# Graph attention followed by two graph layers: all three remainders between the layers on VectorE, with new engine orders

## What was changed

The remainder of chunk 0 in unit W, for the full groups and for the halves of the closing turn, moves from GpSimd to VectorE, so GpSimd has no unit W any more, and the two semaphores for the remainders become one that counts to three. The lists of units of all engines are replaced in the opening, the middle and the closing; each holds the same work in another order. The diff below is cut: it shows the middle lists of TensorE, ScalarE and of GpSimd with the queue, and the code of unit W; left out are VectorE's middle list, all opening and closing lists, and the same edits for the halves.

```diff
 def middle_tensor():
 
     return [
-        (0, ("K", 0)), (-1, ("N", 1, 0)), (-1, ("N", 1, 1)), (0, ("T", 0)), (-1, ("N", 1, 2)), (-1, ("N", 1, 3)),
-        (0, ("T", 1)), (0, ("T", 2)), (0, ("T", 3)), (-1, ("N", 1, 4)), (0, ("K", 1)), (0, ("V", 0)),
+        (0, ("K", 0)), (-1, ("N", 1, 0)), (-1, ("N", 1, 1)), (0, ("T", 0)), (-1, ("N", 1, 2)), (0, ("T", 1)),
+        (-1, ("N", 1, 3)), (0, ("T", 2)), (0, ("T", 3)), (-1, ("N", 1, 4)), (0, ("K", 1)), (0, ("V", 0)),
         (-1, ("N", 1, 5)), (0, ("O", 0)), (0, ("T", 4)), (-1, ("H", 1, 0)), (-1, ("U", 1, 0)), (0, ("T", 5)),
-        (0, ("T", 6)), (0, ("T", 7)), (-1, ("H", 1, 1)), (0, ("K", 2)), (0, ("V", 1)), (-1, ("H", 1, 2)),
-        (-1, ("U", 1, 1)), (0, ("T", 8)), (-1, ("H", 1, 3)), (0, ("T", 9)), (0, ("O", 1)), (-1, ("C", 1, 0)),
-        (0, ("T", 10)), (0, ("T", 11)), (-1, ("C", 1, 1)), (0, ("V", 2)), (-1, ("C", 1, 2)), (0, ("O", 2)),
-        (1, ("A", 0)), (1, ("A", 1)), (1, ("A", 2)), (0, ("D", 0)), (0, ("D", 1)), (-1, ("C", 1, 3)), (0, ("D", 2)),
+        (0, ("T", 6)), (0, ("T", 7)), (-1, ("H", 1, 1)), (0, ("K", 2)), (0, ("V", 1)), (-1, ("U", 1, 1)),
+        (0, ("O", 1)), (0, ("T", 8)), (-1, ("H", 1, 2)), (-1, ("H", 1, 3)), (0, ("T", 9)), (0, ("T", 10)),
+        (0, ("T", 11)), (-1, ("C", 1, 0)), (-1, ("C", 1, 1)), (0, ("V", 2)), (-1, ("C", 1, 2)), (0, ("O", 2)),
+        (-1, ("C", 1, 3)), (1, ("A", 0)), (1, ("A", 1)), (1, ("A", 2)), (0, ("D", 0)), (0, ("D", 1)), (0, ("D", 2)),
         (0, ("N", 0, 0)), (0, ("N", 0, 1)), (0, ("N", 0, 2)), (0, ("N", 0, 3)), (0, ("N", 0, 4)), (0, ("N", 0, 5)),
-        (1, ("B", 0)), (0, ("H", 0, 0)), (0, ("H", 0, 1)), (1, ("B", 1)), (0, ("H", 0, 2)), (0, ("U", 0, 0)),
-        (0, ("H", 0, 3)), (0, ("U", 0, 1)), (0, ("C", 0, 0)), (0, ("C", 0, 1)), (1, ("B", 2)), (0, ("C", 0, 2)),
-        (0, ("C", 0, 3)), (1, ("A", 3)), (1, ("A", 4)), (1, ("B", 3)), (0, ("W", 0)), (0, ("W", 1)), (0, ("W", 2)),
+        (1, ("B", 0)), (0, ("H", 0, 0)), (0, ("H", 0, 1)), (0, ("U", 0, 0)), (0, ("H", 0, 2)), (0, ("H", 0, 3)),
+        (0, ("U", 0, 1)), (0, ("C", 0, 0)), (0, ("C", 0, 1)), (1, ("B", 1)), (0, ("C", 0, 2)), (0, ("C", 0, 3)),
+        (1, ("A", 3)), (1, ("A", 4)), (1, ("B", 2)), (0, ("W", 0)), (0, ("W", 1)), (0, ("W", 2)), (1, ("B", 3)),
         (1, ("A", 5)),
...
 def middle_scalar():
 
     return [
-        (0, ("Q", 0)), (-1, ("N", 1, 0)), (0, ("Q", 1)), (-1, ("N", 1, 1)), (0, ("Q", 2)), (-1, ("N", 1, 2)),
-        (0, ("Q", 3)), (0, ("T", 0)), (-1, ("N", 1, 3)), (0, ("T", 1)), (0, ("T", 2)), (0, ("T", 3)), (1, ("P", 0)),
-        (-1, ("N", 1, 4)), (1, ("P", 1)), (1, ("P", 2)), (0, ("O", 0)), (0, ("Q", 4)), (-1, ("N", 1, 5)),
-        (0, ("Q", 5)), (0, ("Q", 6)), (0, ("Q", 7)), (0, ("T", 4)), (0, ("T", 5)), (0, ("T", 6)), (0, ("T", 7)),
-        (-1, ("E", 1, 0)), (0, ("O", 1)), (0, ("Q", 8)), (0, ("Q", 9)), (0, ("Q", 10)), (0, ("T", 8)),
-        (0, ("Q", 11)), (0, ("T", 9)), (0, ("T", 10)), (0, ("T", 11)), (-1, ("C", 1, 0)), (-1, ("E", 1, 1)),
-        (-1, ("C", 1, 1)), (0, ("O", 2)), (1, ("A", 0)), (-1, ("C", 1, 2)), (0, ("D", 0)), (0, ("D", 1)),
-        (-1, ("C", 1, 3)), (0, ("D", 2)), (0, ("N", 0, 0)), (0, ("N", 0, 1)), (0, ("N", 0, 2)), (0, ("N", 0, 3)),
-        (0, ("N", 0, 4)), (0, ("N", 0, 5)), (0, ("E", 0, 0)), (1, ("A", 1)), (0, ("C", 0, 0)), (0, ("C", 0, 1)),
-        (0, ("E", 0, 1)), (1, ("A", 2)), (0, ("C", 0, 2)), (0, ("C", 0, 3)), (1, ("A", 3)), (0, ("W", 0)),
-        (1, ("A", 4)), (0, ("W", 1)), (0, ("W", 2)), (1, ("A", 5)),
+        (1, ("P", 0)), (0, ("Q", 0)), (-1, ("N", 1, 0)), (0, ("Q", 1)), (-1, ("N", 1, 1)), (0, ("Q", 2)),
+        (-1, ("N", 1, 2)), (0, ("Q", 3)), (0, ("T", 0)), (0, ("T", 1)), (0, ("T", 2)), (0, ("T", 3)),
+        (-1, ("N", 1, 3)), (-1, ("N", 1, 4)), (1, ("P", 1)), (1, ("P", 2)), (0, ("O", 0)), (0, ("Q", 4)),
+        (-1, ("N", 1, 5)), (0, ("Q", 5)), (0, ("Q", 6)), (0, ("Q", 7)), (0, ("T", 4)), (0, ("T", 5)), (0, ("T", 6)),
+        (0, ("T", 7)), (-1, ("E", 1, 0)), (0, ("O", 1)), (0, ("Q", 8)), (0, ("Q", 9)), (0, ("Q", 10)),
+        (0, ("Q", 11)), (0, ("T", 8)), (0, ("T", 9)), (0, ("T", 10)), (0, ("T", 11)), (-1, ("E", 1, 1)),
+        (-1, ("C", 1, 0)), (-1, ("C", 1, 1)), (0, ("O", 2)), (-1, ("C", 1, 2)), (-1, ("C", 1, 3)), (1, ("A", 0)),
+        (0, ("D", 0)), (0, ("D", 1)), (0, ("D", 2)), (1, ("A", 1)), (0, ("N", 0, 0)), (0, ("N", 0, 1)),
+        (0, ("N", 0, 2)), (0, ("N", 0, 3)), (0, ("N", 0, 4)), (1, ("A", 2)), (0, ("N", 0, 5)), (0, ("E", 0, 0)),
+        (0, ("C", 0, 0)), (0, ("E", 0, 1)), (0, ("C", 0, 1)), (0, ("C", 0, 2)), (0, ("C", 0, 3)), (0, ("W", 0)),
+        (0, ("W", 1)), (1, ("A", 3)), (0, ("W", 2)), (1, ("A", 4)), (1, ("A", 5)),
     ]
...
 def middle_others():
 
     return [
-        (0, ("O", 0)), (1, ("P", 0)), (0, ("I", "xn")), (1, ("P", 1)), (1, ("P", 2)), (0, ("O", 1)), (0, ("O", 2)),
-        (1, ("I", "xT")), (0, ("X", 0)), (-1, ("F", 0)), (0, ("R", 0)), (-1, ("F", 10)), (0, ("Y", 0)),
-        (0, ("I", "adjT")), (0, ("W", 0)), (0, ("W", 1)), (-1, ("I", "x1")), (1, ("I", "adj")), (0, ("W", 2)),
-        (0, ("I", "keep")), (-1, ("I", "store")),
+        (0, ("O", 0)), (0, ("I", "xn")), (1, ("I", "xT")), (1, ("P", 0)), (1, ("P", 1)), (0, ("I", "adjT")),
+        (-1, ("I", "x1")), (-1, ("I", "store")), (1, ("I", "adj")), (1, ("P", 2)), (0, ("I", "keep")),
+        (0, ("O", 1)), (0, ("O", 2)), (0, ("X", 0)), (-1, ("F", 0)), (0, ("R", 0)), (-1, ("F", 10)), (0, ("Y", 0)),
     ]
...
@@ -686,11 +676,6 @@
                                       base=0, pattern=[[0, GB], [-1, N]], channel_multiplier=1).then_inc(tri_ok, 1)
                     eng.affine_select(out=tri[:, :, 1, :], in_=adj[:, :, :], compare_op=ALU.is_gt, fill=0.0,
                                       base=0, pattern=[[0, GB], [1, N]], channel_multiplier=-1).then_inc(tri_ok, 1)
-                elif u == ("W", 0):
-
-                    eng.wait_ge(h1_hi_ok, h * DC + 1)
-                    eng.tensor_tensor(hT_lo[:, 0, :], x_pr[:, 0, :], hT_hi[:, 0, :].bitcast(F32),
-                                      ALU.subtract).then_inc(h1_lo0_ok, 1)
                 elif u == ("Y", 0):
...
@@ -923,10 +908,9 @@
                     eng.wait_ge(half_hl_mm[p], 2)
                     eng.wait_ge(half_u_mm[p], 1)
                     eng.tensor_copy(hT_hi[:, c, cols], x_pr[:, c, cols]).then_inc(half_h1_hi[p], 1)
-                    if c > 0:
-                        eng.wait_ge(half_h1_hi[p], c + 1)
-                        eng.tensor_tensor(hT_lo[:, c, cols], x_pr[:, c, cols], hT_hi[:, c, cols].bitcast(F32),
-                                          ALU.subtract).then_inc(half_h1_lo12[p], 1)
+                    eng.wait_ge(half_h1_hi[p], c + 1)
+                    eng.tensor_tensor(hT_lo[:, c, cols], x_pr[:, c, cols], hT_hi[:, c, cols].bitcast(F32),
+                                      ALU.subtract).then_inc(half_h1_lo[p], 1)
                 elif u[0] == "f":
                     p, step = u[1:]
                     if step == 0:
...
@@ -1126,10 +1107,9 @@
                     eng.wait_ge(hl_mm, h * (L * GB) + GB)
                     eng.wait_ge(u_mm, h * (2 * L) + 2)
                     eng.tensor_copy(hT_hi[:, c, :], x_pr[:, c, :]).then_inc(h1_hi_ok, 1)
-                    if c > 0:
-                        eng.wait_ge(h1_hi_ok, h * DC + c + 1)
-                        eng.tensor_tensor(hT_lo[:, c, :], x_pr[:, c, :], hT_hi[:, c, :].bitcast(F32),
-                                          ALU.subtract).then_inc(h1_lo12_ok, 1)
+                    eng.wait_ge(h1_hi_ok, h * DC + c + 1)
+                    eng.tensor_tensor(hT_lo[:, c, :], x_pr[:, c, :], hT_hi[:, c, :].bitcast(F32),
+                                      ALU.subtract).then_inc(h1_lo_ok, 1)
 
...
@@ -1419,10 +1397,8 @@
 
                         if l == 0:
                             eng.wait_ge(x1T_lo_ok, h * DC + c + 1)
-                        elif c == 0:
-                            eng.wait_ge(h1_lo0_ok, h + 1)
                         else:
-                            eng.wait_ge(h1_lo12_ok, h * 2 + c)
+                            eng.wait_ge(h1_lo_ok, h * DC + c + 1)
 
                     cols = slice(m * P, (m + 1) * P)
                     split_product(n_banks[k % 2][:, :],
```

More of the change, by code:

```diff
@@ L428, in graph_blocks @@
         h1_hi_ok = sem("h1_hi_ok")
-        h1_lo0_ok = sem("h1_lo0_ok")
-        h1_lo12_ok = sem("h1_lo12_ok")
+        h1_lo_ok = sem("h1_lo_ok")
         fa_ok = sem("fa_ok")
@@ L443, in graph_blocks @@
             for n in ("n_mm", "n_hi", "n_lo", "hl_mm", "hl_sb", "u_mm", "u_sb", "ut", "ue", "e"))
-        half_c_mm, half_c_sb, half_st, half_mv, half_sc, half_sd, half_y, half_yT, half_h1, half_h1_hi, half_h1_lo0, half_h1_lo12 = (
+        half_c_mm, half_c_sb, half_st, half_mv, half_sc, half_sd, half_y, half_yT, half_h1, half_h1_hi, half_h1_lo = (
             [sem(f"half_{n}{p}") for p in range(2)]
```

(23 more changed lines are left out.)

## What the kernel has to compute

```python
def _L0_gnn_ref(input_graph, adj, Wq, bq, Wk, bk, Wv, bv, beta):
    q, k, v = (_split_heads(input_graph @ W + b) for W, b in ((Wq, bq), (Wk, bk), (Wv, bv)))
    scores = jnp.einsum('bhqd,bhkd->bhqk', q, k) / jnp.sqrt(HD) + beta * adj_e
    scores = jnp.where(adj_e > 0, scores, -9000000000000000.0)
    out = jnp.einsum('bhqk,bhkd->bhqd', jax.nn.softmax(scores, axis=-1), v)
...
def _L1_gnn_ref(hidden_state, adj, W_left, W_right, W_lin, b_lin, ln_a, ln_b):
    for l in range(2):
        m_left, m_right = h @ W_left[l].T, h @ W_right[l].T
        u_left, u_right = h @ m_left.T / temper, h @ m_right.T / temper
        u = u_left * triu(adj, 0) + u_right * triu(adj, 1).T
        delta_exp_u = jnp.exp(u) * adj
        attention = delta_exp_u / (jnp.sum(delta_exp_u, axis=2, keepdims=True) + 1e-10)
        ctx = attention @ (h @ W_lin[l].T + b_lin[l])
        h = jax.nn.relu(_layer_norm(ctx, ln_a[l], ln_b[l]))
x = _layernorm(x + _L0_gnn_ref(...)); x = _layernorm(x + _L1_gnn_ref(x, ...))
```

## Where the time went without the edit

| | before |
|---|---|
| median of 3 executions | 1481.36 us (1480.36 to 1483.7) |
| profiled execution: time, span | 1481.52 us, 1479.8 us |
| TensorE (PE) busy | 1428.1 us, 97% of the span |
| VectorE (DVE) busy | 1110.9 us, 75% |
| ScalarE (ACT) busy | 764.0 us, 52% |
| GpSimd (POOL) busy | 245.0 us, 17% |
| mean granted TensorE clock | 0.989 |

### One profiled run, no edit

The page is one execution under the profiler, slowest core; times in us unless marked ns, Lnnn a source line. Parts: engine busy times, 40 slices in busy tenths (PEclk is TensorE's granted clock), DMA queues, the critical chain, the costliest instruction groups (busy, mean ns, idle before and its releaser), DMA issues.

```text
span 1479.8 us, 30278 instructions
## 1 busy us (share of the span) xinstructions
PE 1428.1 (97%) x10252; PEld 1211.6 (82%) x10252; DVE 1110.9 (75%) x2442; ACT 764.0 (52%) x2422; POOL 245.0 (17%) x225
## 2 busy tenths in 40 slices
PE   7998999999999999999999999999999999999896
PEld 6787887888888888888888888888888888878795
DVE  6575677777786777777777787777767877777787
ACT  6582274472835628265382744628265282744631
POOL 3212011021110201102021210211102011120110
PEclk9999999999999999999999999999999999999998
DMA  6111201101011020201102011010111202011000
GB/s 202 61 38 44 79 23 59 64 28 71 21 57 64 28 92 0 84 36 57 64 28 71 21 57 64 28 71 21 57 64 44 77 10 89 21 57 43 30 22 22
DMA packets 27397, 76.51 MB, mean 52 GB/s; under 512 B 2784, under 2 KB 15072, under 8 KB 27360
## 3 DMA queue, kind: packets, MB, share of 16 engines
q1 hardware_dynamic: 27360, 76.04, 14.8%
HBM read 51.65 MB, written 24.38 MB: 51 GB/s over the span
## 4 chain that ended last, share of the span: by engine, by line
PE 72%; DVE 9%; issue 8%; ACT 6%; POOL 3%; ACTq 0%; DMA 0%; DVEq 0%; POOLq 0%; SPq 0%
PE bank_n L1217 37%; PE bank_s L1217 11%; PE bank_u L1460 8%; PE bank_s L1364 4%; PE bank_n L1470 4%; PE bank_s L1357 2%; ACT pr L778 2%; PE bank_o L1377 2%; DVE xn L1061 1%; POOL xn L670 1%; DVE hT_hi L1128 1%; PE bank_o L1385 1%; POOL rs L677 1%; DVE pr L1029 1%; DVE nmax L1034 1%
## 5 line engine op out<-in xcount | busy, mean ns | idle before, releaser
L778 ACT ACTIVATE pr<-pr,nmax 128x128 f32<-128x128 f32 x768 | 297.4, 392 | 58.4 <-DVE nmax L1034 55.7
L1217 PE MATMUL bank_n<-hT_hi,w_hi 128*128 128x512 f32 (+1 forms) x576 | 234.8, 408 | 12.7 <-DVE nT_lo L1072 7.0
L1217 PE MATMUL bank_n<-hT_hi,w_lo 128*128 128x512 f32 (+1 forms) x576 | 224.9, 390 | 0.0
L1217 PE MATMUL bank_n<-hT_lo,w_hi 128*128 128x512 f32 (+1 forms) x576 | 224.8, 390 | 0.0
L1072 DVE TENSOR_TENSOR nT_lo<-bank_n,nT_hi 128x512 fp32r<-128x512 f32 x180 | 123.8, 688 | 91.3 <-ACT nT_hi L808 91.0
L808 ACT ACTIVATE nT_hi<-bank_n 128x512 fp32r<-128x512 f32 x180 | 106.4, 593 | 149.1 <-PE bank_n L1217 146.9
L1029 DVE SCALAR_TENSOR_TENSOR pr<-bank_s,bias 128x512 f32<-128x512 f32 x192 | 131.5, 685 | 60.6 <-PE bank_s L1357 54.5
L1217 PEld LDWEIGHTS bank_n<-hT_hi,w_hi 128*128 128x128 f32 x576 | 108.8, 189 | 51.2 <-DVE nT_lo L1072 10.5
L778 ACT ACTIVATION_READ_ACCUMULATOR pr<-pr,nmax 128x1 f32 x768 | 146.2, 190 | 0.0
L670 POOL TENSOR_TENSOR xn<-xn,oT 128x512 f32<-128x512 f32 x48 | 61.9, 1290 | 495.2 <-DVE oT L1043 495.2
L1034 DVE TENSOR_REDUCE nmax<-pr 128x4 f32<-128x512 f32 x192 | 131.8, 686 | 6.6
(11 more groups left out here) (197 smaller groups left out, 3201.1 us busy)
## 6 DMA issues: line engine op xcount, KB each, us to landing
xn<-xn_in SPq DMA_DIRECT2D x16, 768.0 KB, 5.0
cs<-xT_in SPq DMA_DIRECT2D x15, 768.0 KB, 4.4
out_dram<-xn SPq DMA_DIRECT2D x15, 768.0 KB, 4.1
pr<-out_dram SPq DMA_DIRECT2D x15, 768.0 KB, 4.3
out_dram<-cs SPq DMA_DIRECT2D x15, 768.0 KB, 4.2
adj<-adj_in SPq DMA_DIRECT2D x16, 256.0 KB, 2.9
adjT<-adjT_in SPq DMA_DIRECT2D x16, 256.0 KB, 2.6
hl<-wl_in SPq DMA_DIRECT2D x2, 576.0 KB, 4.7
```

The lines of the kernel that those rows point to most:

```text
L778: last = eng.activation(pr[:, q % 3, b, :], pr[:, q % 3, b, :], ACT.Exp, bias=nmax[:, q % 3, b:b + 1], accum_out=rsum[:, c, b, j:j + 1])
L1217: last = eng.matmul(out, a(c), b(c), start=(c == 0 and n == 0), stop=(c == DC - 1 and n == 2))
```

## A guess before measuring

The prediction took TensorE to bound the kernel where the change acts. It counted 0.45 us in each of 13 turns, 6 us, less 1.5 us for other moves, and forecast 1477 us, range 1467 to 1489 us.

## Timing with the edit

New time over old: 0.9945, so faster.

The changed kernel takes 1474.05 us (median of five executions, 1472.92 to 1474.89) against 1482.1 us for the kernel before in the same comparison: a ratio of 0.9945, 95% interval 0.9931 to 0.996, so about 8 us or 0.55% faster. The profiled executions have spans of 1473.2 and 1479.8 us.

The account below looks back on a forecast made before the run.

Parts of the forecast that it names:

- the sign of the forecast: Whole kernel: faster by over 0.2%, chance 0.48; within 0.2% had 0.25, slower by over 0.2% had 0.27.
- the forecast chain: Turn boundary: VectorE finishes casts and remainders at about 823.3, so scores, exponentials and first nT_lo come 0.4 to 0.5 us sooner.
- 1.5 us off: Whole kernel: 1.5 us deducted from the gain for what the other moves spoil.
- The term for a turn: Turn boundary: TensorE waits less for nT_lo, 0.45 us in each of 13 turns, 6 us in all.
- The closing, at which I counted nothing: Closing turn: no gain or loss counted.
- The bound by idle time: Middle turns: TensorE busy 1077.4 of 1090 us, so new orders win back at most 12.6 us, about 1 a turn.
- the cast of 1.04 us: Turn boundary: VectorE's cast beside GpSimd's 1.30 us remainder takes 1.04 against 0.42 us, read as the engines slowing each other.
- the strongest way to slower: Start of ScalarE's turn: if the next xT load comes 1 us later, its copy delays the exponentials; about 1489 us.

## Review

### Why the prediction was right, and its size too small

**The cause of the gain.** The main cause is one wait of TensorE at each of 13 turn boundaries. TensorE could reuse a PSUM bank only when VectorE had made nT_lo from it (the remainder of the second graph layer's first projection). That stood behind the first scores, which stood behind VectorE's casts and remainders between the layers. Before, TensorE took 1.19 us from the transposes of the first probabilities to the product that needs the bank; in the changed kernel it takes 0.49 us, and a turn fell from 89.49 to 88.88 us. The 0.70 us there, 0.24 us less waiting ahead of the graph layers, and by difference about 0.3 us lost in other places make the 0.62 us of a turn. From the score product K that follows W of group 1 to the one that follows W of group 14, 13 turns, the profiled executions take 1163.5 and 1155.8 us: 7.7 us. The opening before it is 0.2 us longer in the changed kernel and the closing 0.9 us longer, which leaves the 6.6 us between the spans. The medians differ by 8.05 us; single profiles do not resolve the remaining 1.4 us.

**Either part would have done it.** I credited the gain to the remainder's move from GpSimd to VectorE, with the scores starting as soon as VectorE is done. That is shown for the old lists: with the move alone the kernel took 1473.06 us, and a turn was 0.57 us shorter. But with the new lists alone, and the remainder still on GpSimd, it took 1471.2 us: the sign of the forecast would have come true with the move worth nothing, and that much of it is luck. The lists set one projection unit of TensorE (B3, about 1.6 us) behind the transposes of W, so that VectorE has that much longer before the scores are due: in the changed kernel it waits 0.83 us for TensorE's score product there, so the forecast chain no longer sets the start of the scores. Behind the start of that product they come after 2.23 us before, 1.68 us with the move alone, 1.49 us with the new lists alone and 1.54 us with both. The gains within a turn are not a sum (0.57 us for the move, 0.78 us for the lists, 0.62 us for both), since both remove the same wait.

**Together they are a little worse than the lists alone.** The changed kernel's executions took 1472.92 to 1474.89 us, those with the lists alone 1470.69 to 1471.96 us. With the lists of the changed kernel the move costs 0.17 us a turn: 88.88 against 88.71 us. Where TensorE's projection units alone stood one place later, it cost nothing: 89.01 against 89.00 us. By the start times of TensorE's units in one turn, about 0.05 us of it is lost behind the first transposes of the probabilities and about 0.1 us ahead of unit C, the second graph layer's products of attention and values. The wait was gone already, so the 0.69 us of work that the move gives VectorE in every turn bring nothing there.

**The step that was mis-sized.** I took 0.45 us from each of 13 turns, 6 us, took 1.5 us off for other moves, and forecast about 4.4 us; 8.05 us were measured in the medians and 6.6 us in the profiled spans. The term for a turn was too small: 0.57 us with the move alone and 0.62 us in the changed kernel. I had sized it by the wait that the list of waits names, 0.54 us a turn. The starts of TensorE's units show 0.75 us lost at the same place, since a matmul that is issued and held counts as busy. The 1.5 us off had no row behind it. The opening, of which I said nothing, was worth 2.0 us with the move alone, from W of group 0 to W of group 1. The closing, at which I counted nothing, was 0.9 us longer: TensorE's wait for the normalised x1 grew from 4.4 to 5.8 us there.

**The bound by idle time was not a bound.** I wrote that the new orders can win back 12.6 us of idle time at most. The gain stayed below that, but not for that reason: twelve turns became 7.4 us shorter while idle time fell by 3.1 us, and the other 4.3 us came out of busy time. When B3 alone was moved behind W, four transposes took 1.41 us instead of 0.60 us, all of it called busy.

**The two engines do slow each other.** The forecast read the cast of 1.04 us so, and it holds: 0.42 us once GpSimd's subtraction no longer runs beside it, and in the opening 1.65 us for a subtraction of 0.69 us beside a GpSimd operation of 1.46 us. The Trainium skill says in "SBUF — State Buffer", section "SBUF: two separate sides", that VectorE and GpSimd contend for one pair of ports, held for a whole instruction, by VectorE for an operation with two SBUF inputs or in a two-port mode. The traces agree in part: the subtraction has two SBUF inputs and is stretched, and the addition that reads PSUM keeps its 0.56 us beside GpSimd. Both stretched casts end 0.28 us behind the end of GpSimd's operation (821.97 behind 821.69, 118.71 behind 118.43), sooner than the whole 0.42 us that a cast held back from its start would need; that a cast runs in a two-port mode no run here shows.

**The copy of xT at the head of ScalarE's turn did no harm.** I had named it the strongest way to slower. It waited 0.35 us for the transfer and ended at 819.55; the exponentials were due at 820.77. The later start of the score product, given by B3 ahead of it, makes room for it, so nothing here shows what it would cost without B3.

**A cover moved is a cover missing elsewhere.** W is the transposes between the two graph layers. With B3 alone moved behind W, and the remainder on GpSimd, the kernel took 1484.1 us: the wait for nT_lo went, and one of 0.8 us for the normalised context came at W. With every B unit one place later, so that B2 stands ahead of W and B3 behind it, it took 1475.09 us and a turn 89.00 us. The last 0.3 us down to the 88.71 us of the full new lists lie in other parts of them, which were not taken apart.

### What to carry to other kernels

Where an engine is busy 97% of the time, measure what a stall is worth by the starts of its units, not by its idle time: held matmuls count as busy. When a change has two parts, run each alone; here each alone was at least as fast as both, and the more expensive one brought nothing in the turns once the order was right, though it took 2.0 us off an opening whose order was not. A unit moved to cover one wait must be replaced where it stood: shift the whole row of them by one place.

### What the runs showed of the hardware

- GpSimd's subtraction of 128x512 fp32 raised a VectorE cast of the same shape from 0.42 to 1.04 us (in a turn, 1.30 us of GpSimd) and to 0.79 us (in the opening, 1.27 us), and a GpSimd operation of 1.46 us raised a VectorE subtraction from 0.69 to 1.65 us; an addition with one input in PSUM stayed at 0.56 us.
- In the opening of the kernel before, TensorE had been busy for 5.34 of 8 us at a mean granted clock of 0.79, and then waited 0.99 and 0.88 us with three matmuls between; a granted clock of 0.53 for 3.6 us followed. With the move alone, after 6.32 busy us of 9 at 0.81 and a single wait of 0.87 us, it was 1.00; in the changed kernel, after one wait of 1.37 us, it was 0.75 for 4.5 us. The loss by the clock, 9 matmuls at 0.43 instead of 0.23 us each or 1.8 us, was larger than the wait of 0.88 us that GpSimd's operation led to. That the waits brought the clock down fits these three openings, and no run varied them alone.
